# A fused attention and MLP block: k, q and half of fc1 in the logits' banks, residual and x1 on VectorE

## The chip, the core and the metric

The kernel runs on one core of a Trainium2 chip. The metric is device time in microseconds. Five engines work on their own instruction streams and meet at semaphores: TensorE multiplies into PSUM, VectorE and ScalarE read PSUM and SBUF, GpSimd reads and writes SBUF only, and SyncE's queue (SP) issues DMAs.

## The reference

The input x holds 64 sequences of 64 tokens of 256 features, with one row of conditions for each sequence. Everything is fp32.

```python
ada = silu(c) @ W_ada + b_ada
shift_msa, scale_msa, gate_msa, shift_mlp, scale_mlp, gate_mlp = split(ada, 6)
h = modulate(ln(x), shift_msa, scale_msa)
x = x + gate_msa * attn(h, W_qkv, b_qkv, W_proj, b_proj)      # 16 heads of 16
h = modulate(ln(x), shift_mlp, scale_mlp)
x = x + gate_mlp * (gelu(h @ W_fc1 + b_fc1) @ W_fc2 + b_fc2)  # 256 -> 1024 -> 256
# second layer: emb from quantised conditions and weights
out = rmsnorm(x, rms_weight) * (1 + scale) + shift
```

## The kernel before

The 4096 tokens are cut into 8 tiles of 512 (8 sequences). Turn t works on the attention of tile t, on the MLP of tile t - 1 and on the last norm and store of tile t - 2. `turns` unrolls turns 0 and 1, loops over 2 to 6, and ends with turn 7 and with turn 8, which has the MLP of the last tile alone. Matrices are split into a high and a low part, and `product` takes three matmuls for each chunk (high by high, high by low, low by high). The order on each engine is written out in `body`, and each engine obeys only its own order and the semaphores.

TensorE in a turn from 2 on: v0, v1, k0, k1, q0, q1 (each a bank of 512 columns), the transposes h2_0 and h2_1 of the normalised rows `hn` of the MLP tile, the logits s0 (for the maxima), the second half fc2_1 of the last tile's fc2, s1, fc1_0 and fc1_1, turn_max(0), fc1_2 to fc1_4, turn_max(1), fc1_5 to fc1_7, the transposes h1 of the next tile, the logits sT0, three chunks of fc2_0, the sums den0, sT1, num0, a chunk of fc2_0, den1 and num1 (pv), the rest of fc2_0, and the projection proj0 and proj1.

PSUM has eight banks: four of the logits (`lg`), two of the ring `gemm` (`gb`) and two of the ring `misc` (`tb`). A `Ring` (line 47) hands its banks out in the order of a list of names, and whoever fills a bank waits until the holder before it has been emptied (`wait(pe, *gemm.free(...))`, in `columns_out`). ScalarE empties k with two instructions (`queries_keys`, line 933) and q with one (937); `gelu` (959, 961) makes the high part and the whole value of fc1, and VectorE's `rest` (1299) the low part. s0 waits for q's banks.

VectorE in a turn: half of the values (`lower_values`, 1343 and 1345), the statistics of x1 (1137 to 1148), two of the four blocks of `hn` (1187; ScalarE makes the other two in its own `normalised`, 911, with a negated mean from GpSimd, 1654), the modulation of h2 (1154), the first maxima (1305), the low part of hT2 (`remainder`, 1163), fc2_1 out of its bank (`rows_in`, 1168), `parts(0)` (1316 to 1322: three parts of the maxima for turn_max), the second maxima, `parts(1)`, the first `rest`, the next tile's norm, the other rests, and, at the end, the attention's quotients (`attended`, 1268 to 1287), its low part (1356) and `gated` (1364), which multiplies the projection by its gate and empties proj0 and proj1. v0 and v1 of the next turn wait for those banks.

GpSimd: the power for the reciprocal root (1623), gate and addition of the tile before (`gate_and_add`, 1639 and 1641), the shift of the columns (1630), x_res = x + gated bias (1749), small steps and row shifts of the last norm, and at the turn's end x1 = x_res + o by halves (1775). In turns 0 and 1 it also makes the low parts of W1 and W2 (`weight_remainder`, 1647).

SP: loads of the gates (`gates`, 428: one DMA for each half of the partitions with two vectors, the gated bias and the gate), of the next x, and of the modulation vectors, the stores, and the vectors of the MLP; each waits for the last reader.

## Time and profile before

| | |
|---|---|
| median of 3 runs | 446.75 us (446.7 to 446.94) |
| profiled execution | 447.53 us, its span 445.7 us |
| TensorE busy | 407.8 us (92%) |
| VectorE busy | 341.5 us (77%) |
| ScalarE busy | 266.1 us (60%) |
| GpSimd busy | 192.0 us (43%) |
| mean granted TensorE clock | 0.986 |

The span goes from the first to the last instruction on the engines; what is left of an execution's time lies around it. Turns start with the first matmul of v0: turn 1 at 50.89 us, turn 2 at 104.56, turn 4 at 204.35, turn 7 at 354.17, and turn 8 at 406.26. Matmuls overlap in the records: one of 512 columns is shown with about 0.4 us and the next starts 0.23 us after it. An instruction's duration includes the time for which it is held after it was issued. What stands in brackets at a line's end is the idle time before it and the instruction that ended it.

### The profile page before, as it was taken

Reading aid. Unit: us, or ns where it says so; the run is one execution under the profiler, and the core shown is the slowest. Engines: PE = TensorE matmul, PEld = TensorE weight load, DVE = VectorE, ACT = ScalarE, POOL = GpSimd, SP = SyncE. Lnnn points to the kernel's source line nnn. Section 1 sums busy time; section 2 is a strip of 40 time slices with the busy share of each in tenths; the row PEclk is TensorE's granted clock in tenths of the full one; section 3 lists DMA queues with packets and bytes.
Section 4 is the critical chain, followed back from the end, with each engine's and each line's share of the span. In section 5 each row is a group of like instructions: output and inputs, shape, how many; then the busy total and the mean of one; then the engine's idle time right before and its main releaser. Section 6 shows DMA issues by size and latency. Waiting matters only on the chain.

```text
span 445.7 us, 12880 instructions
## 1 busy us (share of the span) xinstructions
PE 407.8 (92%) x5282; PEld 338.3 (76%) x5282; DVE 341.5 (77%) x650; ACT 266.1 (60%) x443; POOL 192.0 (43%) x166
## 2 busy tenths in 40 slices
PE   3879777999999999999999999999999999979794
PEld 3567655688877878778878878778878878759794
DVE  4997779966697668966797668965797578746995
ACT  1477363664568474875578474865578465852671
POOL 3243354122835156332835155333835255214572
PEclk9999996999999999999999999999999999999898
DMA  8861430037200741038100741038100840086011
GB/s 260 253 145 69 120 85 0 12 76 147 48 23 26 168 96 47 19 87 180 42 5 24 166 96 47 24 90 172 47 0 24 175 89 1 25 180 133 0 49 47
DMA packets 25180, 36.69 MB, mean 82 GB/s; under 512 B 5952, under 2 KB 15616, under 8 KB 24896
## 3 DMA queue, kind: packets, MB, share of 16 engines
q1 hardware_dynamic: 23072, 34.97, 32.5%
q10 hardware_dynamic: 2080, 1.32, 1.1%
q8 instruction: 21, 0.34, 0.3%
q14 instruction: 7, 0.06, 0.0%
HBM read 31.50 MB, written 4.78 MB: 81 GB/s over the span
## 4 chain that ended last, share of the span: by engine, by line
PE 63%; DVE 15%; ACT 13%; issue 4%; POOL 2%; DMA 1%; POOLq 0%; ACTq 0%; DVEq 0%; SPq 0%
PE gb L545 21%; PE tb L545 9%; ACT pT L949 6%; PE tb L575 5%; PE lg L599 4%; PE lg L602 4%; PE gb L575 4%; PE lg L545 3%; DVE st L1137 3%; DVE nmax L1305 2%; PE lg L656 2%; PE gb L656 2%; PE gb L530 2%; POOL rs L1623 2%; PE lg L664 1%
## 5 line engine op out<-in xcount | busy, mean ns | idle before, releaser
L959 ACT ACTIVATE gT_hi<-gb,b1T 128x512 fp32r<-128x512 f32 x56 | 38.6, 690 | 52.6 <-PE gb L545 48.6
L1623 POOL TENSOR_TENSOR rs<-ve,halves 128x4 f32<-128x4 f32 (+1 forms) x17 | 18.8, 1108 | 79.3 <-DVE ve L1148 76.4
L545 PE MATMUL gb<-hT_hi,W_hi 128*128 128x512 f32 x112 | 48.6, 434 | 4.2 <-issue 3.5
L1630 POOL TENSOR_TENSOR whole<-hS,mod 128x512 f32<-128x512 f32 x30 | 36.5, 1239 | 28.2 <-DVE hS L1154 17.5
L545 PE MATMUL gb<-hT_lo,W_hi 128*128 128x512 f32 x112 | 45.3, 405 | 0.0
L1775 POOL TENSOR_TENSOR x<-x_res,hn 128x512 f32<-128x512 f32 x14 | 17.8, 1296 | 63.1 <-DVE hn L1364 63.1
L545 PE MATMUL gb<-hT_hi,W_lo 128*128 128x512 f32 x112 | 44.9, 401 | 0.0
L1163 DVE TENSOR_TENSOR hT_lo<-whole,hT_hi 128x512 fp32r<-128x512 f32 x30 | 30.2, 1039 | 11.9 <-ACT hT_hi L983 11.8
L1305 DVE TENSOR_REDUCE nmax<-lg 128x32 f32<-128x2048 f32 x16 | 36.6, 2285 | 3.6 <-PE lg L602 3.6
L1299 DVE TENSOR_TENSOR gT_lo<-whole,gT_hi 128x512 fp32r<-128x512 f32 x56 | 38.4, 709 | 0.7 <-ACT whole L961 0.7
L961 ACT ACTIVATE whole<-gb,b1T 128x512 f32<-128x512 f32 x56 | 38.1, 681 | 0.0
L1684 POOL TENSOR_TENSOR xo<-xo,vec 128x512 f32<-128x512 f32 x14 | 21.6, 1544 | 34.1 <-DVE xo L1328 34.1
L949 ACT ACTIVATE pT<-lg 128x2048 f32<-128x2048 f32 x16 | 30.1, 1883 | 8.7 <-PE lg L599 8.6
L575 PE MATMUL tb<-W_hi,gT_hi 128*128 128x256 f32 x112 | 33.6, 300 | 0.0
L545 PEld LDWEIGHTS gb<-hT_hi,W_hi 128*128 128x128 f32 x112 | 21.6, 192 | 15.8 <-ACT whole L961 6.8
L599 PEld LDWEIGHTS lg<-qk 32*128 32x128 f32 x1024 | 31.6, 187 | 0.5 <-issue 0.2
L545 PE MATMUL tb<-W_hi,gT_hi 128*128 128x256 f32 x112 | 32.0, 286 | 0.0
L575 PE MATMUL tb<-W_hi,gT_lo 128*128 128x256 f32 x112 | 31.4, 280 | 0.0
L575 PE MATMUL tb<-W_lo,gT_hi 128*128 128x256 f32 x112 | 31.4, 280 | 0.0
L545 PE MATMUL tb<-W_lo,gT_hi 128*128 128x256 f32 x112 | 31.4, 280 | 0.0
L545 PE MATMUL tb<-W_hi,gT_lo 128*128 128x256 f32 x112 | 31.3, 280 | 0.0
L599 PE MATMUL lg<-qk 32*128 32x64 f32 x1024 | 30.8, 267 | 0.1
(216 smaller groups left out, 1247.4 us busy)
## 6 DMA issues: line engine op xcount, KB each, us to landing
vec<-scr SPq DMA_DIRECT2D x14, 768.0 KB, 6.7
gate<-scr SPq DMA_DIRECT2D x16, 512.0 KB, 6.2
out_rows<-xo SPq DMA_DIRECT2D x14, 256.0 KB, 2.2
x_in<-in_x SPq DMA_DIRECT2D x6, 512.0 KB, 3.6
vec<-in_w_fc SPq DMA_DIRECT2D x2, 1024.0 KB, 12.6
qk<-scr SPq DMA_DIRECT2D x2, 768.0 KB, 13.3
stage<-in_w_qkv SPq DMA_DIRECT2D x1, 768.0 KB, 7.0
x_in<-in_x ACTq DMA_DIRECT2D x1, 512.0 KB, 4.3
```

Of the source, the lines that this page charges most:

```text
L545: last = mm(dst, stationary(a, k), moving(b, k), start=(k == 0 and n == 0), stop=(k == chunks - 1 and n == len(PAIRS_HI_LO) - 1))
L575: last = mm(bank[:, s * D:(s + 1) * D], src[a][:, k, tok:tok + P], w[b][:, k, 0:D], start=(k == 0 and s == 0 and n == 0), stop=(k == chunk ...
L599: last = mm(lg[:, i, tk], both, qall[strip, c, tk], start=False, stop=True, skip_group_check=True)
L949: nc.scalar.activation(pT[:, c * NI:(c + 1) * NI, :], lg[:], ACT.Exp).then_inc(*logit.signal_emptied(f"sT{c}", t))
L959: nc.scalar.activation(gT[0][:, j, :], gemm.bank(n, t)[:], ACT.Gelu_apprx_tanh, bias=b1T[:, j:j + 1])
L961: nc.scalar.activation(whole[:, j % WHOLE, :], gemm.bank(n, t)[:], ACT.Gelu_apprx_tanh, bias=b1T[:, j:j + 1]).then_inc(*gemm.signal_emptie ...
L1163: v.tensor_tensor(dst[1][:, c, :], hw[:, c, :], dst[0][:, c, :], ALU.subtract).then_inc(ready, 1)
L1299: v.tensor_tensor(gT[1][:, j, :], whole[:, j % WHOLE, :], gT[0][:, j, :], ALU.subtract).then_inc(g_ready, 1)
L1305: v.tensor_reduce(nmax[:, c, :, :], lg[:].rearrange("p i (b m) -> p i b m", b=NB), AX.X, ALU.max, negate=True).then_inc(*logit.signal_empt ...
L1623: g.tensor_tensor(dst, src, halves[:, 0:src.shape[1]], ALU.pow).then_inc(ready, 1)
L1630: g.tensor_tensor(hw[:, c, :].rearrange("p (b n) -> p b n", b=NB), hS[:, c, :].rearrange("p (b n) -> p b n", b=NB), mod[:, c, :].unsqueeze ...
L1684: g.tensor_tensor(xo[:, s, :], xo[:, s, :], vec2[:, s, 2, :], ALU.add).then_inc(y_ready, 1)
```

## The change

A second view on the logits' four banks, the ring `quad`, holds k0, k1, q0, q1 and fc1_2 to fc1_5 from turn 1 on. `holder` says which ring a name belongs to. k0 waits for the last turn's `pv` to be emptied, s0 for the four banks of k and q, fc1_2 for s1's maxima, and sT0 for fc1_2 to fc1_5. v0, v1, h2, the other fc1 products, den0, num0 and the projection stay in `gemm`.

VectorE takes the additions of x1 into `gated`, half by half, and x_res as `kept`; GpSimd loses both. The statistics of x1 stand ahead of the values, and VectorE normalises all four blocks: ScalarE's `normalised` and GpSimd's negated mean are gone. `parts(0)` stands ahead of `rows_in`. ScalarE's squares follow the rounding of hT2, and GpSimd's first `gate_and_add` follows the shift of the columns. The gates' load is cut in two, `gate0_in` for the gated bias, loaded a turn ahead behind `kept`, and `gate1_in` for the gate; x is loaded behind `kept`. In turn 0 the second W1 remainder on GpSimd waits for `parts(0)` and in turn 1 the W2 remainders wait for s1; ScalarE empties q1 ahead of the second W1 copy; the matmuls of the projected bias follow k0, their operands are made ahead of the modulation, and the third remainder of W_qkv ahead of the gated bias.

```diff
-                    ["v0", "v1", "k0", "k1", "q0", "q1", "h2_0", "h2_1", *fc1_names, "den0", "num0", "proj0",
+                    ["v0", "v1", "h2_0", "h2_1", "fc1_0", "fc1_1", "fc1_6", "fc1_7", "den0", "num0", "proj0",
...
+        quad = Ring([lg[:, i, :] for i in range(NI)], [sem(f"quad_filled{i}") for i in range(NI)],
+                    [sem(f"quad_emptied{i}") for i in range(NI)],
+                    ["k0", "k1", "q0", "q1", "fc1_2", "fc1_3", "fc1_4", "fc1_5"], {-1: ("",)}, {0: [], TILES: []})
+        def holder(name, t):
+            return quad if name in quad.order and not (isinstance(t, int) and t == 0) else gemm
...
+            def gate_rows(tile, which, there):
                 for h in range(2):
-                    sp.dma_start(gate1[h * SEQ:(h + 1) * SEQ, :, :, :],
-                                 row(scr_v, tile)[h, :, 0:2, :].partition_broadcast(SEQ)).then_inc(gate1_in, 16)
+                    sp.dma_start(gate1[h * SEQ:(h + 1) * SEQ, :, which, :],
+                                 row(scr_v, tile)[h, :, which, :].partition_broadcast(SEQ)).then_inc(there, 16)
...
+                gate_rows(0, 0, gate0_in)
+                gate_rows(0, 1, gate1_in)
                 sp.wait_ge(w1_ready, KC)
                 sp.dma_start(W2_32, w_fc2).then_inc(fc2_weights_in, 16)
...
+                sp.wait_ge(hn1_ready, NS)
+                sp.wait_ge(x_res_ready, 1)
+                gate_rows(1, 0, gate0_in)
+                sp.dma_start(x_in[:], x_v[2]).then_inc(x_in_ready, 16)
...
-                    sp.wait_ge(x_res_ready, t)
                     for n in ("proj0", "proj1"):
                         sp.wait_ge(*gemm.emptied(n, u))
-                    gates(t)
+                    gate_rows(t, 1, gate1_in)
...
-                        sp.wait_ge(x_res_ready, t + 1)
-                    sp.dma_start(x_in[:], row(x_v, t + 1)).then_inc(x_in_ready, 16)
+                    sp.wait_ge(x_res_ready, t + 1)
+                    if not (isinstance(t, int) and t == 1):
+                        sp.dma_start(x_in[:], row(x_v, t + 1)).then_inc(x_in_ready, 16)
+                    gate_rows(t + 1, 0, gate0_in)
...
+                ring = holder(name, t)
+                if ring is gemm:
+                    wait(pe, *gemm.free(name, t))
+                elif name == "k0":
+                    pe.wait_ge(*logit.emptied("pv", t - 1))
+                elif name == "fc1_2":
+                    pe.wait_ge(*logit.emptied("s1", t))
+                product(ring.bank(name, t)[:], lambda a, k: w[a][:, k, col:col + P], lambda b, k: src[b][:, k, :], KC
+                        ).then_inc(*ring.signal_filled(name, t))
...
+                if name == "sT0" and holder("q0", t) is quad:
+                    for j in range(2, 6):
+                        pe.wait_ge(*quad.emptied(f"fc1_{j}", t))
...
+                if holder("q0", t) is gemm:
+                    pe.wait_ge(*gemm.emptied(f"q{c}", t))
+                elif name == "s0":
+                    for n in ("k0", "k1", "q0", "q1"):
+                        pe.wait_ge(*quad.emptied(n, t))
...
                     columns_by_chunk("k0", D)
+                    biased_projection()
                     pe.wait_ge(w_ready, 2)
                     columns_out("q0", t, Wqkv, 0, hT1)
...
-            def normalised(t):
-                act.wait_ge(ln2_shift, t + 1)
-                for s in (0, 1):
-                    nc.scalar.activation(hn[:, s, :], x1[:, s, :], ACT.Identity, bias=nm2[:, s:s + 1],
-                                         scale=rs2[:, s:s + 1]).then_inc(hn2_ready, 1)
...
                     queries_keys("k1")
+                    queries_keys("q1")
                     nc.scalar.copy(mlp_splits[1][1][0], mlp_splits[1][0]).then_inc(w1_hi, 1)
-                    queries_keys("q1")
...
-                if mlp:
-                    normalised(u)
-                if attn:
                     queries_keys("q0")
                     queries_keys("q1")
+                if mlp:
+                    rounded(hT2[0], hw2, hw2_ready, u * KC, hT2_hi)
                 if late:
                     squares(w, 0)
-                if mlp:
-                    rounded(hT2[0], hw2, hw2_ready, u * KC, hT2_hi)
...
+            def kept(t):
+                wait_x(dve, t)
+                dve.wait_ge(gate0_in, (t + 1) * 32)
+                v.tensor_tensor(x_res[:], x_of(t)[:], gate1[:, :, 0, :], ALU.add).then_inc(x_res_ready, 1)
...
                     dve.wait_ge(gate1_in, (t + 1) * 32)
+                    dve.wait_ge(x_res_ready, t + 1)
+                    if mlp:
+                        dve.wait_ge(x1_kept, u + 1)
                     for k, n in enumerate(("proj0", "proj1")):
+                        s = slice(2 * k, 2 * k + 2)
                         dve.wait_ge(*gemm.filled(n, t))
-                        v.tensor_tensor(o[:, 2 * k:2 * k + 2, :],
-                                        gemm.bank(n, t)[:].rearrange("p (s f) -> p s f", s=2),
-                                        gate1[:, 2 * k:2 * k + 2, 1, :], ALU.mult
-                                        ).then_inc(*gemm.signal_emptied(n, t))
+                        v.tensor_tensor(o[:, s, :], gemm.bank(n, t)[:].rearrange("p (s f) -> p s f", s=2),
+                                        gate1[:, s, 1, :], ALU.mult).then_inc(*gemm.signal_emptied(n, t))
+                        dve.wait_ge(*gemm.emptied(n, t))
+                        v.tensor_tensor(x1[:, s, :], x_res[:, s, :], o[:, s, :], ALU.add).then_inc(x1_ready, 1)
...
                     v.tensor_tensor(Wp[1][:], Wp32, Wp[0][:], ALU.subtract).then_inc(w_ready, 1)
+                    kept(0)
                     attended(0)
...
                 if attn:
+                    dve.wait_ge(x1_ready, (u + 1) * 2)
+                    statistics(u, x1, st2, mv2, ve2, ln2_step)
                     lower_values("v0")
                     lower_values("v1")
                 if mlp:
-                    dve.wait_ge(x1_ready, (u + 1) * 2)
-                    statistics(u, x1, st2, mv2, ve2, nm2, ln2_step)
+                    normalised(u, range(NS), x1, mv2, rs2, ln2_rstd, hn2_ready)
+                if attn:
+                    kept(t)
                 if attn and not late:
                     magnitudes()
                 if mlp:
-                    normalised(u, (2, 3), x1, mv2, rs2, ln2_rstd, hn2_ready)
                     dve.wait_ge(mod2_in, (u + 1) * 16)
                     columns(gemm, ("h2_0", "h2_1"), t, mod2)
...
                     maxima(0)
                 if mlp:
                     remainder(u, hT2, hT2_hi, hw2, hT2_ready)
+                if attn:
+                    parts(0)
                 if late and attn:
                     rows_in(misc, "fc2_1", t, b2, mlp_rows[:, 2:4, :])
                 if attn:
-                    parts(0)
                     maxima(1)
...
                 if mlp:
-                    scale_and_shift(u, ln2_step, ve2, rs2, nm2, ln2_rstd, ln2_shift)
+                    pool.wait_ge(ln2_step, (u + 1) * 3)
+                    power(ve2[:], rs2[:], ln2_rstd)
+                if mlp and attn and not late:
+                    pool.wait_ge(mods_out, 32)
+                if mlp:
+                    shift_columns(u, mod2, mod2_in, [gemm.emptied(n, t) for n in ("h2_0", "h2_1")], hw2, hw2_ready)
+                if attn and not mlp:
+                    weight_remainder(mlp_splits[0], 0, w1_hi, w1_ready)
+                    pool.wait_ge(nparts_ready, 1)
+                    weight_remainder(mlp_splits[1], 1, w1_hi, w1_ready)
+                    next_rstd(t)
+                    next_columns(t)
+                if attn and not late and mlp:
+                    pool.wait_ge(*logit.filled("s1", t))
+                    weight_remainder(mlp_splits[2], 0, w2_hi, w2_ready)
+                    weight_remainder(mlp_splits[3], 1, w2_hi, w2_ready)
                 if late:
                     pool.wait_ge(vec2_in, (w + 1) * 32)
                     pool.wait_ge(x1_kept, w + 1)
                     gate_and_add(0, w, misc.emptied("fc2_0", u), mlp_rows, vec2[:, :, 0, :], mlp_gated, xo, xo,
                                  x2_ready)
-                if mlp and attn and not late:
-                    pool.wait_ge(mods_out, 32)
-                if mlp:
-                    shift_columns(u, mod2, mod2_in, [gemm.emptied(n, t) for n in ("h2_0", "h2_1")], hw2, hw2_ready)
-                if attn and not mlp:
-                    weight_remainder(mlp_splits[0:KC], w1_hi, w1_ready)
-                    next_rstd(t)
-                    next_columns(t)
-                if attn and not late and mlp:
-                    weight_remainder(mlp_splits[KC:], w2_hi, w2_ready)
-                if attn:
-                    wait(pool, x1_ready, t * 2)
-                    wait_x(pool, t)
-                    pool.wait_ge(gate1_in, (t + 1) * 32)
-                    g.tensor_tensor(x_res[:], x_of(t)[:], gate1[:, :, 0, :], ALU.add).then_inc(x_res_ready, 1)
-                if late:
                     mean_square(w, 0)
...
-                if more:
-                    pool.wait_ge(x_res_ready, t + 1)
-                    if mlp:
-                        pool.wait_ge(x1_kept, u + 1)
-                    for k, n in enumerate(("proj0", "proj1")):
-                        s = slice(2 * k, 2 * k + 2)
-                        pool.wait_ge(*gemm.emptied(n, t))
-                        g.tensor_tensor(x1[:, s, :], x_res[:, s, :], o[:, s, :], ALU.add).then_inc(x1_ready, 1)
```

## Rows read from the trace of the kernel before

**Rows 1.** Stretch (turns 1, 4), us, busy PE, PEld, DVE, ACT, POOL, clock, DMA share, GB/s.
```profile
50.90:104.56 53.66, 46.70 (x606) 36.81 (x607) 43.65 (x82) 30.21 (x44) 17.89 (x12) 0.94 0.24 53
...
204.35:254.28 49.93, 49.18 (x649) 40.50 (x649) 38.33 (x75) 32.12 (x52) 23.07 (x20) 1.00 0.33 76
```

**Rows 2.** Order of time, TensorE's matmuls of turn 4: start, us, what, idle before.
```profile
210.04 0.39 PE L545 MATMUL gb<-hT_hi,Wqkv_lo 128*128 128x512 f32 x1
210.54 0.50 PE L545 MATMUL gb<-hT_hi,Wqkv_hi 128*128 128x512 f32 x1
...
213.24 0.39 PE L545 MATMUL gb<-hT_hi,Wqkv_lo 128*128 128x512 f32 x1
213.98 1.23 PE L530 MATMUL gb<-idn,hn 128*128 128x128 f32 x8 [0.36 <-ACT qk L937]
...
226.35 0.48 PE L545 MATMUL gb<-hT_hi,W_hi 128*128 128x512 f32 x1
...
234.15 0.50 PE L545 MATMUL gb<-hT_hi,W_hi 128*128 128x512 f32 x1
```

**Rows 3.** The same view, ScalarE, turn 4.
```profile
209.04 2.88 ACT L933 ACTIVATE qk<-gb,bk_s,par_s 128x512 f32<-128x512 f32 x4 [0.77 <-PE gb L545]
...
213.26 1.25 ACT L937 ACTIVATE qk<-gb,bqk 128x512 f32<-128x512 f32 x2
```

**Rows 4.** The same view, VectorE, turn 4.
```profile
203.60 1.39 DVE L1364 TENSOR_TENSOR hn<-gb,gate 128x512 f32<-128x512 f32 x2 [0.49 <-PE gb L575]
206.09 0.42 DVE L1343 COPY v<-gb 64x256 f32<-64x256 f32 x1 [1.09 <-PE gb L545]
...
208.75 1.41 DVE L1137 BATCH_NORM_STATS2 st<-x 128x6 f32<-128x256 f32 x4
...
218.60 2.40 DVE L1163 TENSOR_TENSOR hT_lo<-whole,hT_hi 128x512 fp32r<-128x512 f32 x2
...
223.03 1.30 DVE L1318 TENSOR_TENSOR nmax<-nmax,nparts 128x32 f32<-128x32 f32 x1
...
225.66 2.28 DVE L1305 TENSOR_REDUCE nmax<-lg 128x32 f32<-128x2048 f32 x1
...
233.07 1.38 DVE L1187 TENSOR_SCALAR hn<-x_in,mv,rs 128x256 f32<-128x256 f32 x4
```

**Rows 5.** The same view, GpSimd, turn 4.
```profile
210.93 1.01 POOL L1623 TENSOR_TENSOR rs<-ve,halves 128x4 f32<-128x4 f32 x1 [4.01 <-DVE ve L1148]
...
217.44 2.41 POOL L1749 TENSOR_TENSOR x_res<-x_in,gate 128x1024 f32<-128x1024 f32 x1
```

**Rows 6.** The same view, turn 0: GpSimd, then VectorE, then TensorE.
```profile
23.02 4.69 POOL L1647 TENSOR_TENSOR W_lo<-vec,W_hi 128x1024 fp32r<-128x1024 f32 x2 [7.83 <-ACT W_hi L1011]
...
43.62 2.38 POOL L1749 TENSOR_TENSOR x_res<-x_in,gate 128x1024 f32<-128x1024 f32 x1
...
25.36 2.38 DVE L1316 CAST nparts<-nmax 128x32 bf16<-128x32 f32 x1
...
43.70 2.85 DVE L1268 SCALAR_TENSOR_TENSOR stage<-stage 128x512 f32<-128x512 f32 x1
...
48.70 0.39 PE L575 MATMUL gb<-Wp_hi,hT_hi 128*128 128x256 f32 x1 [2.78 <-DVE hT_lo L1356]
```

**Rows 7.** The same view, turn 1: GpSimd, then VectorE, then TensorE.
```profile
64.17 5.10 POOL L1647 TENSOR_TENSOR W_lo<-vec,W_hi 128x1024 fp32r<-128x1024 f32 x2
...
65.10 4.72 DVE L1163 TENSOR_TENSOR hT_lo<-whole,hT_hi 128x512 fp32r<-128x512 f32 x2
69.74 2.35 DVE L1316 CAST nparts<-nmax 128x32 bf16<-128x32 f32 x1
...
69.92 0.77 PE L545 MATMUL gb<-hT_hi,W_hi 128*128 128x512 f32 x1 [3.48 <-issue]
```

**Rows 8.** Busy time by stretch (columns as in the first group), turn 1.
```profile
69.90:74.30 4.40, 4.38 (x10) 3.50 (x11) 4.30 (x5) 1.27 (x2) 2.15 (x1) 0.50 0.00 0
```

**Rows 9.** Order of time, VectorE, start of the last turn.
```profile
409.42 0.69 DVE L1444 TENSOR_TENSOR x<-x_res,hn 128x512 f32<-128x512 f32 x1
```

79 lines of the change are left out of this document (33 added, 46 removed).

## The prediction

> **What bounds the kernel now.** I read the busy time by turn first, then TensorE's order of instructions in one steady turn, then the engines that end its gaps, then the two opening turns. A steady turn takes 49.93 us and TensorE is busy for 49.18 us of it at full clock, with VectorE at 38.33, ScalarE at 32.12 and GpSimd at 23.07 [rows 1]. So the six turns 2 to 7 are bound by TensorE's stream, and a change there can win only the gaps in it. Turn 1 takes 53.66 us with TensorE busy for 46.70 at a granted clock of 0.94: there is slack to win. Turn 0 and the head take 50.90 us.
>
> Gaps in a steady turn: from the first of these twelve matmuls of q0 and q1 at 210.54 to the last at 213.24 there are eleven spacings in 2.70 us, 0.245 each. The last matmul of k1 starts at 210.04, the first of q0 at 210.54: 0.255 us more than one spacing, a wait for ScalarE to empty k0's bank. The last of q1 starts at 213.24, the transposes (h2_0) at 213.98: 0.495 us more, and ScalarE's q instruction is named [rows 2]. From fc1_2 at 226.35 to fc1_7 at 234.15 there are 30 matmuls, 7.35 us at 0.245, and one turn_max of about 0.24 us (an estimate: one matmul spacing); 0.2 us is left for the waits of five products on the two-bank ring [rows 2]. These come to 0.95 us a turn.
>
> **Banks for k, q and fc1_2 to fc1_5 (turns 1 to 7).** k0, k1, q0, q1 get a bank of the logits' each, so q0 no longer waits for k0, and h2_0 no longer waits for q's bank (it reuses v0's). That gives 0.255 + 0.495 = 0.75 us if nothing comes late instead. Two things could. First, hn2_ready. Second, s0 now waits for all four emptied banks. ScalarE's four k instructions take 2.88 us from 209.04 and the two q ones 1.25 [rows 3]: 4.1 us from k0's filling. q1 is filled at about 213.2 and emptied 0.7 later (half of 1.25 and a start), at 213.9; with the transposes starting at 213.23, s0 comes up 1.16 later (an estimate: eight transposes at about half a 512-column matmul's spacing and their start), at 214.4. Spare: 0.5 us.
>
> **x1 and the statistics on VectorE.** At the end of a turn gated() starts at 203.60 and takes 1.39 us for two halves, 0.70 each [rows 4]. An addition of x_res, 128x512 from SBUF, costs 0.69 us in the last turn, where the same order already stands [rows 9]. Half by half: 0.70 + 0.69 + 0.70 + 0.69 = 2.8 us with small gaps, so x1 is ready at 206.5. proj0's bank is free at 204.3 as before, so v0 starts unchanged; proj1's is free about 0.7 us later, at 205.7, and v1 needs it 12 matmuls of 256 columns, half of 0.245 us each, after v0's start at 204.35, at 205.8. I cost it at nothing; if that cover of 0.1 us fails, it costs up to 0.6 us a turn. The statistics then start at 206.5 in place of 208.75 [rows 4], 2.2 us earlier; GpSimd's power comes to 208.7 to 209.8 in place of 210.93 to 211.94 [rows 5]. Meanwhile VectorE copies the values, four of 0.42 us [rows 4], done at about 210.2. Their banks are v0's and v1's, and only h2_0 and h2_1 wait for them. Four normalisations cost 1.38 us [rows 4]: hn is ready at 211.6. TensorE wants it at 213.2. Spare: 1.6 us, so the two ScalarE normalisations, GpSimd's negated-mean product and the latter's handshake go from the path and nothing takes their place.
>
> **x_res on VectorE (kept).** GpSimd's instruction of 2.41 us on 128x1024 goes [rows 5]. No row shows it on VectorE: from below, two 128x512 additions at 0.69, 1.4 us, from above GpSimd's 2.41. I take 1.4, nearest in engine and kind. It stands after the normalisations, 211.6 to 213.0, where h2_0 is not yet there (its modulation started at 214.67 before, and will at about 213.9): hidden with 0.9 us, and still just hidden at 2.41 with a delay of 0.1. On SP, x_in and the first gate rows now wait for x_res_ready: that comes at 213.0, earlier than the 219.9 at which GpSimd's instruction ended [rows 5]; the gate load is cut into two of half the size, one turn ahead of its use. On this queue the stores wait behind them, and they do not get later. Cost nothing.
>
> **What that frees.** GpSimd's reads held VectorE: hT_lo at 218.60 took 2.40 us for two of 0.65 while GpSimd's x_res ran to 219.85 [rows 4, 5], and a 32-column subtraction at 223.03 took 1.30 us [rows 4]. Now gate_and_add(0), two instructions of 1.3 us, follows the shift of columns, so hT_lo is held about as long, but not needed until s1 has run (TensorE still has fc2_1 in between). parts(0) now stands ahead of the wait for fc2_1. The second maxima, at 225.66 before [rows 4], starts as soon as s1 is filled, about 222.6, and takes 2.3 us: emptied at 224.9. This is a new wait for TensorE: fc1_2 takes a logits bank, and wants it at 226.35 - 0.75 = 225.6. Spare: 0.7 us. Then fc1_2 to fc1_7 run through without ring waits, 0.2 us more gained. What follows (h1, sT0, exp, fc2, proj) moves with fc1_7, as ScalarE's chain of gelu, squares, table load and exp hangs on it.
> Bounds of a steady turn: gain 0.4 us (v1 or s0 late by half) to 1.2 (transposes gain too). I take 1.05, slightly over the 0.95 of the gaps, for the mid-transposes' wait. Six turns: 6.3 us.
>
> **Turn 0.** GpSimd's two W1 remainders ran 23.02 to 27.7, and a VectorE cast at 25.36 lasted 2.38 us behind the second one [rows 6]. The second now waits for parts(0): 2.2 us gained on VectorE. But s1 must come first. q1's bank empties before the W1 copy, so s1 starts when the first maxima end (25.3) and ends at 26.4; its maxima then run 26.5 to 28.8 and not to 30.6. That is 1.8; the earlier bias links bring 0.2, the projection of the bias behind k0 costs nothing (q0 0.3 later, but k1 waits for ScalarE). Then the newton step at 43.70 lasted 2.85 us, held by x_res on GpSimd (43.62, 2.38) [rows 6]; free it costs 0.69: 2.15 us. TensorE waited 2.78 us at 48.70 for this chain [rows 6], so it is passed on. kept(0) falls where VectorE waited for the inverse, and delays the first quotient by 0.4 at most, ahead of num0: nothing. Sum 1.85 + 2.15 = 4.0 us; from 2.5 to 4.5.
>
> **Turn 1.** W2's remainders ran 64.17 to 69.27 and x_res behind them; hT_lo took 4.72 us from 65.10, the cast at 69.74 another 2.35, and TensorE idled 3.48 us before fc1_0 at 69.92 [rows 7], and then ran for 4.40 us at a granted clock of 0.50, the lower of its two levels (1.2 GHz) [rows 8]. Now the remainders wait for s1. hT_lo is free (1.3 us), but parts(0) follows at the very time s1 is filled: I expect each remainder (2.35) to hold one of its four steps, so parts(0) ends 2 x 2.35 + 0.6 = 5.3 us after hT_lo's end. Before, from 65.10 to the end of parts(0) (69.74 + 2.35 + 0.6 = 72.7) there were 7.6 us; now there are 1.3 + 5.3 = 6.6. With the 0.75 us of the banks ahead of it, as in a steady turn, 1.7 us are gained. fc1_2 starts at the second maxima's end, as it did, and from there VectorE's queue sets the turn (quantised, rests, embedding). A second spell of half clock stays possible there; VectorE has its own chain as cover.
> The rule of the Trainium skill (SBUF — State Buffer, "Who interferes with whom"): a VectorE instruction with two SBUF inputs and a GpSimd one that reads SBUF exclude each other for the whole instruction, and the one issued first wins, while a tensor_reduce never contends. The long rows above agree (2.38 for a cast, 4.72 for two subtractions; the maxima keep 2.29). By it alone, if parts(0) were issued whole before the remainder, the hold would be nothing, which is the second case below.
>
> **Sum.** 4.0 + 1.7 + 6.3 = 12.0 us. The profiled execution's span is 445.7 and its own time 447.53: 435.5. The median shown, 446.75, is 0.78 below that execution, so 434.7 for the median. What a measurement here can tell from no change is 0.2%, 0.9 us.
>
> **The rivals.**
> A, parts(0) in turn 1 is through before the remainders: second maxima 4.3 us earlier, 430.4. For it: both start within a tenth. Against it: the alternation at 65.10. Chance 0.10.
> B, no gain in steady turns: v1's bank or s0's four banks eat the 1.05: 441.0. For it: spares of only 0.1 and 0.5 us. Against: s0's wait is for an engine whose queue has shrunk. Chance 0.13.
> C, the opening turns give nothing, since the moved GpSimd work holds other VectorE steps: 440.7. Chance 0.08.
> D, slower: fc1_2 waits for the second maxima. If VectorE's added 3.5 us a turn (2 x 0.69, 1.4, 2 x 0.35) leave them where they were, they end at 227.94, against 225.6: 2.34 us a turn, 14.0 in six: 448.7 with the other gains, and up to 13.2 more (462) if each gap brings a spell like that of [rows 8], where 4.40 us at half clock lose 2.2. It ends slower than before from 2.2 us of wait a turn. Against: the added steps fall in VectorE's idle time. Chance 0.05.
> The case that k and q in the new banks bring nothing because ScalarE's queue is the limit is part of B: that queue needs 4.1 us for k and q, the products need 5.8.
>
> **How the numbers follow.** The forecast, 434.7, has 0.64 (431.5 to 438.5 by its bounds). The range 431.0 to 441.0 takes in the forecast's, B and C and leaves out A and D. Faster by over 0.2% 0.93, within 0.02, slower 0.05.
>
> **What would show it.** Turns of 48.9 us; q0's first matmul 0.25 us after k1's last; h2 at 0.25 after q1's; fc1_2 behind turn_max with no gap; s1's maxima 3 us earlier; v0 of turn 1 at about 46.9 (50.89 before) and of turn 2 at 98.9 (104.56); the newton step of turn 0 at 0.69. Wrong: a gap before fc1_2 named after VectorE's maxima, or before v1 named after gated, or GpSimd's W2 remainder over fewer VectorE steps.

## The result, and the profile after

The changed kernel takes 431.74 us (median of 4 runs, 430.78 to 434.17), against 446.85 for the kernel before on the same chip (4 runs, 446.7 to 447.14): a ratio of 0.967, 95% interval 0.963 to 0.971. The forecast was 434.7 with a range of 431.0 to 441.0. The total lies within the range, but the parts of the sum don't agree with it: two were twice or more too small, and one, the largest for a single turn, did not come. That they add up to a total inside the range is in part luck.

| | before | after | difference | forecast |
|---|---|---|---|---|
| profiled execution, span | 445.7 us | 429.9 us | -15.8 | -12.0 |
| start of turn 1 | 50.89 | 50.66 | -0.23 | -4.0 |
| turn 1 | 53.67 | 49.06 | -4.61 | -1.7 |
| turns 2 to 6, each | 49.92 | 47.80 | -2.12 | -1.05 |
| turns 7 and 8 | 91.53 | 91.17 | -0.36 | -1.05 |
| VectorE / GpSimd busy | 341.5 / 192.0 | 345.6 / 149.2 | | |

The view by windows of the kernel after, for turn 1, turn 4 and turn 7 (columns as in [rows 1]):

```profile
50.66:99.72 49.06, 44.68 (x607) 36.78 (x607) 43.16 (x86) 29.21 (x42) 12.05 (x8) 0.97 0.21 46
195.29:243.07 47.78, 47.28 (x648) 40.56 (x649) 39.42 (x79) 31.06 (x50) 17.31 (x16) 1.00 0.32 77
338.73:391.70 52.97, 47.88 (x640) 41.21 (x641) 33.10 (x60) 29.96 (x48) 15.36 (x15) 0.97 0.37 82
```

A steady turn is still TensorE's, 47.28 of 47.78 us busy. That is 1.90 us less busy time than in [rows 1] for the same matmuls, so most of what went had been counted as work and not as gaps. The length of a steady turn repeats closely: it is 47.76 to 47.82 us in the traces of the changed kernel and of the six kernels below that differ from it only in the opening or the last turns, so that turn lengths tell more here than the medians of whole runs. TensorE's order in turn 4, to be read against [rows 2]:

```profile
198.26 0.40 PE L559 MATMUL lg<-hT_hi,Wqkv_hi 128*128 128x512 f32 x1
...
203.50 0.39 PE L559 MATMUL lg<-hT_hi,Wqkv_lo 128*128 128x512 f32 x1
203.74 0.49 PE L544 MATMUL gb<-idn,hn 128*128 128x128 f32 x3
...
215.33 0.40 PE L559 MATMUL gb<-hT_hi,W_lo 128*128 128x512 f32 x1
215.78 0.47 PE L559 MATMUL lg<-hT_hi,W_hi 128*128 128x512 f32 x1
```

From k0 at 198.26 to the last matmul of q1 at 203.50 there are 23 spacings in 5.24 us, 0.228 each, and h2_0 follows 0.24 later. fc1_2 at 215.78 follows fc1_1 at 215.33 with only the first turn_max between them (0.45 us from one start to the next). VectorE in the same turn (against [rows 4]):

```profile
197.33 1.41 DVE L1159 BATCH_NORM_STATS2 st<-x 128x6 f32<-128x256 f32 x4
...
201.04 1.38 DVE L1207 TENSOR_SCALAR hn<-x,mv,rs 128x256 f32<-128x256 f32 x4
202.34 1.22 DVE L1217 TENSOR_TENSOR x_res<-x_in,gate 128x1024 f32<-128x1024 f32 x1
...
212.80 2.29 DVE L1331 TENSOR_REDUCE nmax<-lg 128x32 f32<-128x2048 f32 x1 [0.45 <-PE lg L631]
```

hn is done at 202.4, 1.3 us before TensorE takes it at 203.74; the second maxima end at 215.09, 0.7 us before fc1_2 starts. The new waits have about the spares that the prediction gave them (1.6 and 0.7). `kept` costs 1.22 us.

A part of the gain stands where no bank wait was taken away. The product fc2_1, the same 48 matmuls of 256 columns into the ring `misc`, and s1 behind it, before and after:

```profile
216.28 0.39 PE L545 MATMUL tb<-W_hi,gT_hi 128*128 128x256 f32 x1
222.11 1.21 PE L602 MATMUL lg<-qk 32*64 32x128 f32 x64
...
205.89 0.39 PE L559 MATMUL tb<-W_hi,gT_hi 128*128 128x256 f32 x1
211.56 1.21 PE L631 MATMUL lg<-qk 32*64 32x128 f32 x64
```

It took 5.83 us and takes 5.67: its matmuls follow each other at 0.117 us before and 0.114 after, at a granted clock of 1.00 in both. Inside products of 512 columns, with no wait between, the spacing is 0.232 to 0.235 before and 0.228 to 0.230 after.

### The profile page after: what moved, and what is told of

The parts are those of the page before. It is cut to its first block, busy times and chain, and to the rows that moved or that the text cites. A ratio compares the mean times of both kernels' runs of the same rounds, so it can differ in the third digit from the quotient of the medians.

```text
span 429.9 us, 12862 instructions
## 1 busy us (share of the span) xinstructions
PE 397.0 (92%) x5282; PEld 340.2 (79%) x5282; DVE 345.6 (80%) x679; ACT 258.8 (60%) x429; POOL 149.2 (35%) x137
## 4 chain that ended last, share of the span: by engine, by line
PE 67%; DVE 13%; ACT 11%; issue 4%; POOL 3%; DMA 1%; POOLq 0%; ACTq 0%; SPq 0%; DVEq 0%
PE lg L559 15%; PE gb L559 13%; PE tb L559 9%; ACT pT L974 6%; PE tb L595 6%; PE lg L631 4%; PE lg L628 4%; PE gb L595 4%; PE lg L679 2%; PE gb L679 2%; DVE nmax L1331 2%; PE lg L687 2%; ACT L1119 1%; DMA qk<-in_w_ada 1%; DVE hn L1395 1%
## 5 line engine op out<-in xcount | busy, mean ns | idle before, releaser
L1325 DVE TENSOR_TENSOR gT_lo<-whole,gT_hi 128x512 fp32r<-128x512 f32 x56 | 42.8, 787 | 0.8 <-ACT whole L986 0.8
L1711 POOL TENSOR_TENSOR xo<-xo,vec 128x512 f32<-128x512 f32 x14 | 21.7, 1551 | 42.4 <-DVE xo L1354 42.4
L1183 DVE TENSOR_TENSOR hT_lo<-whole,hT_hi 128x512 fp32r<-128x512 f32 x30 | 27.7, 954 | 8.2 <-ACT hT_hi L1008 7.9
L559 PE MATMUL lg<-hT_hi,W_hi 128*128 128x512 f32 (+1 forms) x88 | 32.1, 364 | 0.2 <-DVE hT_lo L1514 0.2
L559 PE MATMUL lg<-hT_lo,W_hi 128*128 128x512 f32 (+1 forms) x88 | 30.9, 351 | 0.0
L559 PE MATMUL lg<-hT_hi,W_lo 128*128 128x512 f32 (+1 forms) x88 | 30.7, 349 | 0.0
L984 ACT ACTIVATE gT_hi<-gb,b1T 128x512 fp32r<-128x512 f32 x28 | 19.3, 688 | 17.8 <-PE gb L559 15.9
L1001 ACT COPY v<-gb 64x256 f32<-64x256 f32 x28 | 10.3, 368 | 28.4 <-PE gb L559 28.2
L1008 ACT CAST hT_hi<-whole 128x512 fp32r<-128x512 f32 x28 | 16.8, 618 | 15.2 <-POOL whole L1664 15.2
L1673 POOL TENSOR_TENSOR pT<-pT,vec 128x512 f32<-128x512 f32 x14 | 18.0, 1288 | 22.7 <-DVE pT L1188 22.7
```

What stands on the lines that cost most here:

```text
L559: last = mm(dst, stationary(a, k), moving(b, k), start=(k == 0 and n == 0), stop=(k == chunks - 1 and n == len(PAIRS_HI_LO) - 1))
L984: nc.scalar.activation(gT[0][:, j, :], ring.bank(n, t)[:], ACT.Gelu_apprx_tanh, bias=b1T[:, j:j + 1])
L1183: v.tensor_tensor(dst[1][:, c, :], hw[:, c, :], dst[0][:, c, :], ALU.subtract).then_inc(ready, 1)
L1325: v.tensor_tensor(gT[1][:, j, :], whole[:, j % WHOLE, :], gT[0][:, j, :], ALU.subtract).then_inc(g_ready, 1)
L1673: g.tensor_tensor(rows, rows, gate[:, s, :], ALU.mult).then_inc(gated, 1)
L1711: g.tensor_tensor(xo[:, s, :], xo[:, s, :], vec2[:, s, 2, :], ALU.add).then_inc(y_ready, 1)
```

## Where turn 0 and turn 1 differ from the forecast

In turn 0: first one line of before, VectorE's step that quantises the conditions. Then after: VectorE's wait for the matmuls of the projected bias, the first lines of GpSimd and VectorE that meet, the first maxima, s1, the window around it, and the newton step.

```profile
21.12 0.34 DVE L1256 TENSOR_SCALAR xo<-xo,cst 64x256 f32<-64x256 f32 x1
...
19.12 0.68 DVE L1266 TENSOR_TENSOR vec<-lg,pT 64x512 f32<-64x512 f32 x1 [1.40 <-PE lg L741]
22.14 2.39 POOL L1681 TENSOR_TENSOR W_lo<-vec,W_hi 128x1024 fp32r<-128x1024 f32 x1 [6.78 <-ACT W_hi L1036]
22.26 2.41 DVE L1282 TENSOR_SCALAR xo<-xo,cst 64x256 f32<-64x256 f32 x1
25.35 2.29 DVE L1331 TENSOR_REDUCE nmax<-lg 128x32 f32<-128x2048 f32 x1
27.74 2.01 PE L631 MATMUL lg<-qk 32*64 32x128 f32 x64 [3.25 <-DVE nmax L1331]
27.00:34.00 7.00, 6.26 (x112) 5.66 (x116) 5.41 (x14) 2.01 (x5) 2.36 (x1) 0.55 0.89 232
45.60 0.69 DVE L1294 SCALAR_TENSOR_TENSOR stage<-stage 128x512 f32<-128x512 f32 x1
```

The newton step is at 0.69 us, as forecast (2.85 in [rows 6]). But GpSimd's first remainder, in [rows 6] at 23.02, now starts at 22.14, and meets a VectorE step that quantises the conditions (line 1282): 2.41 us for 64x256 elements, where the next two such steps take 0.28. Both had moved. The remainder starts 0.88 us earlier, since ScalarE's copy ahead of it, which before waited for its load until 21.90, now starts at 21.03. The VectorE step comes 1.14 us later (21.12 before): VectorE idles 1.40 us for the matmuls of the projected bias, which now stand behind k0. Before, it was through 1.6 us ahead of the remainder. The first maxima start at 25.35 and not at 23.04, and s1 waits 3.25 us for them. From 26.5 us, within that gap, to 33.3 TensorE gets the lower of its two clock levels (granted clock 0.50; s1's 64 matmuls take 2.01 us, 1.20 at full clock in e4_w1_waits). What the forecast had removed at one place came back at another.

In turn 1, after:

```profile
63.79 2.08 PE L631 MATMUL lg<-qk 32*64 32x128 f32 x64 [1.90 <-DVE nmax L1331]
64.00:66.00 2.00, 2.00 (x65) 1.67 (x54) 1.65 (x7) 1.10 (x1) 0.01 (x1) 0.51 0.00 0
65.99 4.74 POOL L1681 TENSOR_TENSOR W_lo<-vec,W_hi 128x1024 fp32r<-128x1024 f32 x2 [2.84 <-PE lg L631]
65.50 0.19 DVE L1348 TENSOR_TENSOR nparts<-nmax,nparts 128x32 bf16<-128x32 f32 x1
68.49 2.29 DVE L1344 TENSOR_TENSOR nmax<-nmax,nparts 128x32 f32<-128x32 f32 x1
```

The remainders wait for s1. s1 ran at half clock (the level lasts from 64.0 to 67.4) and took 2.08 us, so that parts(0) was over (65.69) before the first remainder began at 65.99. That is rival A in turn 1: no step of parts(0) held, one of parts(1) (2.29 us), and 4.6 us gained where 1.7 was forecast. TensorE still idles 1.00 and 1.20 us later in this turn, at 79.99 and 81.84, for steps at the end of VectorE's queue.

## Experiments: the two halves of the change alone

**Only the banks.** The ring `quad`, the waits that go with it and, in turn 1, TensorE's wait for the conditions ahead of k0 go into the kernel before; the order of work on VectorE, GpSimd and SP stays. Of its diff only the list of names is shown.

```diff
-                    ["v0", "v1", "k0", "k1", "q0", "q1", "h2_0", "h2_1", *fc1_names, "den0", "num0", "proj0",
+                    ["v0", "v1", "h2_0", "h2_1", "fc1_0", "fc1_1", "fc1_6", "fc1_7", "den0", "num0", "proj0",
...
```

> The kernel before with the bank change alone: k, q and fc1_2 to fc1_5 in the logits' banks, x1 and x_res still on GpSimd, the statistics behind the values. Theory (the banks pay only with the vector work moved): h2_0 now waits for hn, which came at 213.7 before, so 0.3 us of the 1.3 before the transposes is won; fc1_2 wants its bank at about 226.0, the second maxima end at 227.9, so 1.9 us are lost, and 0.7 us won on the ring behind it. Steady turn 50.8 us (49.93 before), a gap named after the maxima ahead of fc1_2, median about 452. Rival (the banks carry the gain by themselves): steady turn 47.8 to 48.5 us, median 435 to 440.

Measured: 453.08 us, ratio 1.013 (1.008 to 1.017), steady turns of 50.86 us: slower than before by over 1%, clear of the noise, as the theory on record had it (50.8 and about 452). In turn 4 (its own line numbers):

```profile
223.34 1.28 DVE L1341 TENSOR_TENSOR nmax<-nmax,nparts 128x32 f32<-128x32 f32 x1
224.65 1.32 DVE L1343 CAST nparts<-nmax 128x32 bf16<-128x32 f32 x1
...
226.12 2.29 DVE L1328 TENSOR_REDUCE nmax<-lg 128x32 f32<-128x2048 f32 x1
```

Two steps of parts(0) are held behind GpSimd, the second maxima end at 228.41, and fc1_2 starts at 228.46 after an idle time of 1.61 us named after them. It is rival D's mechanism, met when the rest of the change is absent.

**Only the work on VectorE** (k, q and all of fc1 back in the two-bank ring):

```diff
-                return quad if name in quad.order and not (isinstance(t, int) and t == 0) else gemm
+                return gemm
```

> The changed kernel with k, q and fc1 back in the two-bank ring, all else as changed. Theory: the ring's waits and the restarts behind them return (the twelve products take 0.017 us more per matmul and the waits 1.0 us), only the wait ahead of the transposes shrinks, since ScalarE no longer normalises between k and q. Steady turn 49.3 us, the openings as in the changed kernel (4.8 us earlier at turn 2), median about 439. Rival (the vector work carries the gain): steady turn 47.8 us and 432. Rival (it brings nothing but the openings): 49.9 and 442.

Measured: 457.0 us, ratio 1.019 (1.013 to 1.025), turns of 51.32 us. The theory on record fell, by 2 us a turn. In turn 4:

```profile
209.52 1.41 DVE L1159 BATCH_NORM_STATS2 st<-x 128x6 f32<-128x256 f32 x4
...
211.48 0.42 DVE L1369 COPY v<-gb 64x256 f32<-64x256 f32 x1
...
212.39 0.50 PE L559 MATMUL gb<-hT_hi,Wqkv_hi 128*128 128x512 f32 x1 [1.78 <-DVE v L1371]
```

With the statistics ahead of the values, VectorE copies the first value at 211.48, and k0, which here takes v0's bank, waits 1.78 us for that. The values may come late only because k no longer takes their bank. So the banks alone cost 0.94 us a turn, all the rest alone 1.40, and together they give 2.12: each removes the wait that the other would make. fc2_1 takes 5.66 us here and 5.83 with the banks alone: its closer matmuls come with this half and not with the banks. Which of its moves does it isn't shown.

**Only k and q in the new banks** (fc1_2 to fc1_5 back in the ring, the rest as changed):

```diff
-                    ["k0", "k1", "q0", "q1", "fc1_2", "fc1_3", "fc1_4", "fc1_5"], {-1: ("",)}, {0: [], TILES: []})
+                    ["k0", "k1", "q0", "q1"], {-1: ("",)}, {0: [], TILES: []})
...
```

> The changed kernel with fc1_2 to fc1_5 back in the two-bank ring, k and q in the logits' banks. Theory: the stretch from fc1_0 to the transposes goes back from 11.73 to 12.41 us, the stretch of k and q stays: steady turn 48.5 us, six turns 4.1 us longer, median about 436. Rival (fc1's banks matter little, the second maxima are the limit): 432.

Measured: 433.37 us (431.39 to 434.75), ratio 0.969 (0.964 to 0.973), turns of 48.29 us. fc1's banks are worth 0.51 us a turn. The whole run doesn't separate from the changed kernel's: its trace has only 1.80 us of the stall in turn 7 that is the subject further down, against 3.83. What a ring wait costs can be read here: the first two matmuls of a product on the ring,

```profile
219.01 0.40 PE L559 MATMUL gb<-hT_hi,W_lo 128*128 128x512 f32 x1
219.38 0.50 PE L559 MATMUL gb<-hT_hi,W_hi 128*128 128x512 f32 x1
219.71 0.39 PE L559 MATMUL gb<-hT_lo,W_hi 128*128 128x512 f32 x1
```

are 0.37 and 0.33 us behind the one before, against 0.23 between undisturbed ones: 0.14 us of waiting, and 0.10 more for the start behind it, which idle time alone doesn't show. The slower start isn't tied to a bank: in the changed kernel fc1_0, behind s1, has it too (212.69 to 213.03).

## Experiments: the orders inside the change

Three kernels undo one order each; all else is the changed kernel.

**Values first.** The statistics of x1 behind `lower_values`.

```diff
-                    dve.wait_ge(x1_ready, (u + 1) * 2)
-                    statistics(u, x1, st2, mv2, ve2, ln2_step)
                     lower_values("v0")
                     lower_values("v1")
+                    dve.wait_ge(x1_ready, (u + 1) * 2)
+                    statistics(u, x1, st2, mv2, ve2, ln2_step)
```

> The changed kernel with the statistics of x1 back behind VectorE's copies of the values, as before the change. Theory 1 (the spare is what the trace of after shows): hn was done at 202.3 and TensorE took it at 203.74, a spare of 1.4 us; the values that now stand ahead can only be copied once v0 and v1 are filled (about 198.3 for v1), so the statistics run at about 199.2 and not at 197.3, GpSimd's inverse and the normalisations 1.9 to 2.6 us later: the transposes h2 wait 0.5 to 1.2 us, a turn takes 48.3 to 49.0 us in place of 47.78, and the run 435 to 440. Theory 2: the values can be copied while x1 is still being added and the order is worth nothing: 47.8 us a turn, 431.7.

Measured: 436.88 us (433.26 to 439.08), ratio 0.974 (0.967 to 0.981), turns of 48.51 us, 0.73 more. hn comes at 206.12 to 207.50, and h2 starts at 207.56 after an idle time of 0.40. Theory 1 holds, at the low end of its bound. Of the 0.73 us, 0.55 stand ahead of h2 and 0.19 in fc2_1, which takes 5.85 us in these turns; in turn 3, where it takes 5.66, the turn has 48.36.

**x_res on GpSimd** in turns 2 to 7, behind the shift of the columns.

```diff
-                if attn:
+                if attn and not late:
                     kept(t)
...
+                if attn and late:
...
+                    g.tensor_tensor(x_res[:], x_of(t)[:], gate1[:, :, 0, :], ALU.add).then_inc(x_res_ready, 1)
```

> The changed kernel with the sum x_res (x plus the gated bias) back on GpSimd in turns 2 to 7, at its old place behind the shift of columns. Theory 1: its 2.4 us go ahead of gate_and_add(0), which then ends at about 212.5 in place of 210.1 in turn 4, so VectorE's parts(0) (four steps from 210.6 on) are held by 1.3 to 2.6 us, the second maxima end at 216.4 to 217.5 in place of 215.09, and fc1_2 (wanted at 215.78) waits 0.6 to 1.7 us: 48.4 to 49.5 us a turn, 436 to 443. Theory 2: the forecast's reading that x_res on VectorE is only moved work with a spare of 1.6 us at the other end: no change, 47.8 us a turn, 431.7.

Measured: 434.22 us (433.32 to 437.65), ratio 0.973 (0.966 to 0.979), turns of 48.53 us, 0.75 more. In turn 4:

```profile
207.57 2.40 POOL L1777 TENSOR_TENSOR x_res<-x_in,gate 128x1024 f32<-128x1024 f32 x1
208.63 3.58 DVE L1183 TENSOR_TENSOR hT_lo<-whole,hT_hi 128x512 fp32r<-128x512 f32 x2
212.14 1.25 DVE L1342 CAST nparts<-nmax 128x32 bf16<-128x32 f32 x1
216.92 0.50 PE L559 MATMUL lg<-hT_hi,W_hi 128*128 128x512 f32 x1 [0.53 <-DVE nmax L1331]
```

x_res and the gate's product behind it hold VectorE's two subtractions (3.58 us; 2.47 in the changed kernel, 1.28 undisturbed in turn 1), then the addition (1.60 us from 211.75) a cast of 32 columns, and fc1_2 waits for the second maxima. By turn lengths theory 1 holds; the total is 1.8 us below its bound, because turns 7 and 8 took 90.46 us here (92.62 in e5_w2_waits), with 2.27 us of the stall told below. The same element work costs 1.22 us on VectorE at a place where it waits anyway.

**parts(0) behind the rows of fc2_1**, its place before.

```diff
-                if attn:
-                    parts(0)
                 if late and attn:
                     rows_in(misc, "fc2_1", t, b2, mlp_rows[:, 2:4, :])
                 if attn:
+                    parts(0)
                     maxima(1)
```

> The changed kernel with parts(0) back behind the rows of fc2_1 on VectorE, as before the change. Theory 1: rival D in small: the rows are taken at 211.66 in turn 4, parts(0) follows at 212.4 and meets GpSimd's gate_and_add(1) (two instructions of 1.3 us from 212.43 on), which holds one or two of its steps, so that the second maxima start at 214.4 to 215.7 and end 216.7 to 218.0: fc1_2, wanted at 215.78, waits 0.9 to 2.2 us, 48.7 to 50.0 us a turn, 438 to 447. Theory 2: the spare of 0.7 us covers the four short steps, no hold: 47.8 to 48.0 us a turn, 431.7 to 433.

Measured: 441.31 us (437.58 to 443.67), ratio 0.984 (0.977 to 0.992), turns of 49.46 to 49.64 us, 1.7 to 1.9 more. In turn 4 two of the four steps are held,

```profile
215.04 1.29 DVE L1344 TENSOR_TENSOR nmax<-nmax,nparts 128x32 f32<-128x32 f32 x1
...
216.58 1.17 DVE L1348 TENSOR_TENSOR nparts<-nmax,nparts 128x32 bf16<-128x32 f32 x1
220.01 0.50 PE L559 MATMUL lg<-hT_hi,W_hi 128*128 128x512 f32 x1 [1.48 <-DVE nmax L1331]
```

and fc1_2 idles 1.48 us. Of the three orders this one moves least, four instructions of 0.2 us, and is worth the most: it takes them out of the way of GpSimd's gate and addition (215.00 to 217.71).

## Experiments: the opening turns

**The first W1 remainder later**, behind VectorE's conditions' steps:

```diff
+                    pool.wait_ge(prep, PREP_MOD2 - 2)
                     weight_remainder(mlp_splits[0], 0, w1_hi, w1_ready)
```

> The changed kernel with one wait more: in turn 0 GpSimd's first W1 remainder waits until VectorE has quantised the conditions, so that it cannot hold that step (2.41 us at 22.26). Theory (that hold delays the first maxima and s1 by 2.3 us and lets the clock fall): first maxima at 23.0 in place of 25.35, s1 at 25.3 in place of 27.74 and 1.2 us long in place of 2.0, v0 of turn 1 at 46.5 in place of 50.66; in turn 1 s1 may then be filled earlier and the W2 remainders hold parts(0), which takes back 2; median 427.5 to 430. Rival (something else sets turn 0): v0 of turn 1 stays at 50.7 and the median at 431.7.

Measured: 429.42 us (427.94 to 431.28), ratio 0.959 (0.954 to 0.964). Turn 1 starts at 47.51, 3.15 us earlier than in the changed kernel, and a microsecond later than expected. From its trace:

```profile
22.07 0.35 DVE L1282 TENSOR_SCALAR xo<-xo,cst 64x256 f32<-64x256 f32 x1
23.09 2.29 DVE L1331 TENSOR_REDUCE nmax<-lg 128x32 f32<-128x2048 f32 x1
25.49 1.20 PE L631 MATMUL lg<-qk 32*64 32x128 f32 x64 [1.18 <-DVE nmax L1331]
62.50:67.00 4.50, 4.50 (x21) 3.31 (x22) 3.84 (x4) 1.05 (x2) 3.82 (x2) 0.50 0.01 4
65.68 2.27 DVE L1344 TENSOR_TENSOR nmax<-nmax,nparts 128x32 f32<-128x32 f32 x1
```

The held step and the half clock of turn 0 are gone and the gap is down from 3.25 to 1.18 us, which shows where most of turn 0's missing 3.8 us went: the hold, and with it the gap and the clock. But turn 1 takes 49.98 us and not 49.06. Its spell at half clock lasts 6.8 us, from 61.7 to 68.5, against 3.4 in the changed kernel. parts(0) is through at 62.54, ahead of the remainder at 63.18, and not held, so that the loss which the theory allowed for came in another way.

**The W2 remainders apart** (besides): the first behind parts(0), beside the second maxima, the second behind the first gelu remainder.

```diff
-                    pool.wait_ge(*logit.filled("s1", t))
+                    pool.wait_ge(nparts_ready, t * KC + 1)
                     weight_remainder(mlp_splits[2], 0, w2_hi, w2_ready)
+                    pool.wait_ge(g_ready, u * FC + 1)
                     weight_remainder(mlp_splits[3], 1, w2_hi, w2_ready)
```

> The changed kernel with GpSimd's first remainder of W1 behind the conditions' steps (as e4_w1_waits) and, new, GpSimd's two remainders of W2 in turn 1 apart: the first waits for parts(0), so that it runs beside the second maxima, the second for the first of VectorE's gelu remainders. Theory 1: in turn 1 VectorE's held step (2.27 us at 65.68 in e4_w1_waits) lay on the path; without it turn 1 takes about 47.8 us in place of 49.98, and the run about 427.2. Theory 2: TensorE was busy there from 64 to 76 us, for half of that time at half clock, so the held step was hidden: turn 1 stays at 49.5 to 50 us unless the clock stays up, and the run at about 429.2.

Measured: 428.78 us (428.41 to 432.14), ratio 0.961 (0.955 to 0.967); turn 1 takes 47.48 us. No step of parts(0) or parts(1) is held (0.17 to 0.20 us each); a later step of 0.17 us is (0.74). Turn 1 lost its 2.5 us, but against e4_w1_waits that doesn't decide between the theories. The spell at half clock is shorter as well, 3.4 us (61.0 to 64.4) against 6.8. In both traces TensorE runs from fc1_0 on without an idle time until it waits for VectorE's embedding step:

```profile
79.02 0.66 PE L544 MATMUL tb<-idn,hn 128*128 128x128 f32 x4 [0.48 <-DVE xo L1454]
76.72 0.66 PE L544 MATMUL tb<-idn,hn 128*128 128x128 f32 x4 [0.48 <-DVE xo L1454]
```

The first line is of e4_w1_waits, the second of e5_w2_waits. It waits 0.48 us in each: TensorE, with the longer half clock, and VectorE, with the held step, were late by the same 2.3 us, so either alone would have kept most of the loss. The changed kernel is the better neighbour: its spell in turn 1 has the same 3.4 us, its parts(1) is held, and TensorE waits 1.00 and 1.20 us for VectorE where e5_w2_waits has only the 0.48. Its turn 1 is 1.6 us longer, which speaks for theory 1. The total is 1.6 us above theory 1: the two last turns took 92.62 us here, the next question.

## Experiments: the last two turns

In the changed kernel turn 7 has a stall that nothing on the engines explains: TensorE stops inside the second product pv, after 25 of its 64 matmuls. The resuming matmuls and the window around them:

```profile
383.89 0.76 PE L687 MATMUL lg<-pT,v 128*32 128x64 f32 x39 [3.83 <-issue]
384.00:388.00 4.00, 4.00 (x56) 3.91 (x55) 1.38 (x2) 1.57 (x2) 0.00 (x0) 0.61 1.04 220
```

In the trace of before the same place has 1.82 us. The steady turns don't have it: they run the loop's code, and in turns 4 to 6 no instruction load shows in the DMA view, while turns 7 and 8 are written out and their DMA view shows loads of 16 KB on a queue named instruction. The DMA view of the changed kernel for 376 to 384 us (queue and kind: packets, MB, share of 16 engines) has both:

```profile
q1 hardware_dynamic: 745, 1.79, 102.4%
q8 instruction: 1, 0.02, 1.1%
```

The data queue alone takes the whole of the 16 engines: SP's loads of vec2 and of last_vec are under way, each of them two DMAs of 768 KB (3 MB in all, twice what the expectations say). Three kernels move one or both behind pv, beginning with last_vec.

```diff
-                sp.wait_ge(*logit.filled("sT1", LAST))
+                sp.wait_ge(*logit.filled("pv", LAST))
                 for h in range(2):
                     sp.dma_start(last_vec[h * SEQ:(h + 1) * SEQ, :, :, :],
...
+                    if late and attn and not more:
+                        sp.wait_ge(*logit.filled("pv", LAST))
                     for h in range(2):
...
+                    half_power(0)
+                    half_power(1)
```

All three start from the kernel of e5_w2_waits, which was run again unchanged as e10_w2_again. The first wait alone is e9_late_vectors, both are e11_both_late, and e12_powers_first besides moves two `half_power` of GpSimd's last turn ahead of its `gate_and_add(0)`.

> The kernel of e5_w2_waits unchanged, as the neighbour on the same chip for e9_late_vectors: about 428.5, with turn 7's first pv product again held for about 3.8 to 4.1 us by 'issue'.

> As e5_w2_waits, and in the last turn SP issues the two loads of last_vec (768 KB, read only in the middle of turn 8) behind the product pv of turn 7 and not behind sT1. Theory 1: the wait of 3.8 to 4.1 us before pv's matmuls in turn 7 (1.8 in the trace of before), put down to issue, is TensorE's own instructions arriving late, because their load shares the DMA engines with this burst, which keeps all 16 busy: without it the wait falls to about 1.8 us or less, the spell at half clock behind it (0.72 and 0.50 of 384 to 388 us in the trace of after) goes too, and the run gains 2 to 3.5 us: 425 to 426.5. Theory 2: the stall belongs to the unrolled code of turn 7 and doesn't depend on the burst, or the first load of 768 KB (vec2) is enough for it: wait of 3.8 to 4.1 us as before, and 428.5, or slower if last_vec then comes late.

> As e9_late_vectors, and turn 7's own load of vec2 (768 KB) is issued behind pv of turn 7 too, so that no load of SP is under way while TensorE comes to the pv products. Theory 1: the rest of the wait put down to issue (2.41 us in e9_late_vectors) belongs to the first burst: it falls to 1 us or less and turns 7 and 8 together take at most 90 us in place of 90.91 (92.55 with both loads early), unless GpSimd, which read vec2 at 386.6 in e5_w2_waits, now waits for the landing at about 387 to 388. Theory 2: it belongs to the code itself, which turn 7 runs for the first time: 2.0 to 2.6 us stay, and turns 7 and 8 take about 91 us.

> As e11_both_late, and in the last turn GpSimd's two inverse roots of the last tile's statistics stand ahead of its gate_and_add(0), which waits for vec2. In the trace of e11_both_late the wait put down to issue was gone, yet turns 7 and 8 took 91.02 us: VectorE waited 4.61 us for the inverse root, which stood behind gate_and_add(0), which waited for vec2's landing, and TensorE idled 3.19 us before the transposes h2. Theory 1: that order gave the gain back; now the transposes start about 3.2 us earlier, turns 7 and 8 take about 87.8 us, and the run 423 to 424. Theory 2: vec2's late landing sets the end by another way (the previous tile's rows, its stores, or mod2, which lands behind vec2): 90 to 91 us and 426 to 427 as before.

| | wait by issue in turn 7 | turns 7 and 8 | time | ratio, interval |
|---|---|---|---|---|
| both loads early (e10) | 4.12 | 92.55 | 427.56 (425.07 to 429.9) | 0.952 (0.948 to 0.956) |
| last_vec behind pv (e9) | 2.41 | 90.91 | 427.96 (425.51 to 428.8) | 0.953 (0.949 to 0.956) |
| both behind pv (e11) | none | 91.02 | 426.87 (425.53 to 428.5) | 0.955 (0.949 to 0.961) |
| and the powers first (e12) | none | 90.06 | 426.34 (424.0 to 429.5) | 0.952 (0.947 to 0.956) |

The stall goes in two steps with the two loads, to nothing. The first step alone would prove little: the theory of e9 asked for 1.8 us or less, and kernels with both loads early have 1.80 (e3), 1.82 (before), 2.01 (e1) and 2.27 (e7) as well as 3.75 to 4.12. The instruction queue says more. Times of turn 7, from its first matmul:

| | 16 KB packet on q8 | second pv: stops, or is run | goes on |
|---|---|---|---|
| before | 42.6 to 42.8 | stops at 43.6 | 45.5 |
| changed kernel | 42.4 to 42.6 | stops at 41.3 | 45.2 |
| e10 | 42.6 to 42.8 | stops at 41.3 | 45.4 |
| e9 | 40.7 to 40.9 | stops at 41.3 | 43.7 |
| e11 | 37.1 to 37.3 | run from 40.8 | |
| e12 | 37.5 to 37.7 | run from 40.8 | |

In all twelve traces with the stall TensorE goes on 2.6 to 3.0 us after the packet of this place; in the two without it the packet is there over 3 us before pv. So TensorE waits for instructions, and both loads out of the way bring them some 5 us earlier. It also shows why the stall grew from before to after: TensorE comes to the place 2.3 us earlier in its turn, and the packet comes at nearly the same time. Why it does is open.

The time is another thing. In e9 the spell at half clock, which theory 1 let go, lasts 6.8 us as in e10 (378.2 to 385.0), and the median didn't move: theory 1 missed there in all its numbers. In e11 the gain was handed on, as its trace shows:

```profile
385.09 1.27 POOL L1675 TENSOR_TENSOR pT<-pT,vec 128x512 f32<-128x512 f32 x1 [17.58 <-DMA vec<-scr]
388.39 0.73 DVE L1496 TENSOR_SCALAR hn<-x,mv,rs 128x256 f32<-128x256 f32 x2 [4.61 <-POOL rs L1659]
389.18 1.12 PE L803 MATMUL gb<-idn,hn 128*128 128x128 f32 x4 [3.19 <-DVE hn L1496]
```

GpSimd waits for vec2, the inverse root waits behind it, VectorE 4.61 us for that and TensorE 3.19 for VectorE; the stretch behind runs at half clock for 10 us (388.4 to 398.7). In e12 the first transposes start 53.05 us after turn 7's start in place of 56.40, the 3.3 us that theory 1 expected. But TensorE then idles 3.36 us for the second half of hn, and a clock of 0.59 and 0.56 follows from 392 to 400: at the end 0.96 us of it is left, and the time is the one that theory 2 gave, though not for its reason. The medians of the four don't separate, and the same kernel gave 0.961 and 0.952 on two chips, so a microsecond here is told by the trace alone.

The Trainium skill (Runtime: NRT & Kernel Launch, "Instruction fetch mechanics") says that each engine's instructions are refilled in blocks of 16 KiB over a DMA queue of its own, and that the cost of this is mostly hidden. The size agrees with the trace on the queue q8 (21 packets, together 0.34 MB, in the whole of the changed kernel: 16 KB each), but not on a second instruction queue, q14 (7 packets, 0.06 MB, 8 to 9 KB each); "hidden" doesn't hold while data loads fill the DMA engines: 1.8 to 4.1 us with both loads ahead of the stretch, none with both behind it.

The best pair of numbers, e12 with 0.952 (0.947 to 0.956), is faster than the changed kernel with 0.967 (0.963 to 0.971), though the two weren't run side by side, and one kernel moved by 0.009 between two chips. The traces bear it out in the opening: turn 2 starts at 99.72 us in the changed kernel and at 94.04 and 95.64 in e10 and e12. e10, without the last turns' edits, is as good.

## Why the prediction was right or wrong

- **Sum.** 12.0 us forecast, 15.8 in the spans. Inside the range by errors of both signs, and so in part by luck: +3.8 in turn 0, -2.9 in turn 1, -5.4 in turns 2 to 6, +0.7 at the end. The direction, and the mechanism of the steady turns, were right. Rival C's sum should read 440.4 (434.7 + 5.7) and not 440.7.
- **Banks for k and q** ("0.255 + 0.495 = 0.75"): right mechanism, size wrong. From k0 to h2_0 1.16 us went (6.64 to 5.48). I took 0.245, the mean spacing over q0 and q1, as the undisturbed one. It held the slow start behind q0's wait (0.34) and a smaller one of q1 (0.27). Away from these the spacing was 0.232 before and is 0.228 now, and a start behind a wait costs 0.10 more.
- **fc1's banks** (0.2): 0.51 a turn by e3_kq_only, by the same error.
- **The rest of a steady turn**: fc1_0 to h1 went from 12.41 to 11.73 us, s0 to s1 from 6.97 to 6.79, h2 to s0 from 1.16 to 1.03. The stretch s0 to s1 has no bank in it that changed: these 0.18 us are fc2_1's closer matmuls, a term that the sum didn't have and whose cause is open. My bound of 1.2 for a steady turn was too low for both reasons, the 0.245 and this.
- **Spares** (forecast, then measured): hn 1.6 (1.3), second maxima 0.7 (0.7), v1's bank 0.1 (no gap before v1), s0 0.5 (no idle time named), and the cost of `kept` 1.4 (1.22): right, or nearly. e6, e7 and e8 show that each was small: an order undone costs 0.73, 0.75 and 1.8 us a turn.
- **Rival B** falls (the steady turns gained). **Rival C**, "the moved GpSimd work holds other VectorE steps", came true in turn 0 and not in turn 1. The step that failed is "1.85", with what it rests on: the first remainder was taken to stay where it was (23.02; it came at 22.14), and "the projection of the bias behind k0 costs nothing" left out that VectorE waits 1.40 us for it. Both put VectorE's step beside the remainder, which held it for 2.41 us, and the first maxima came 2.3 us later and not at the same time.
- **Newton step** (2.15): right by itself at 0.69, but its 2.15 us went into the delay from the start of the same turn.
- **Turn 1** ("each remainder to hold one of its four steps"): wrong, and it went as in rival A. The margin was 0.3 us (65.69 to 65.99), and s1 had taken 0.9 us longer than at full clock; that it would have failed at full clock is argued, not tried. In e4_w1_waits parts(0) escapes too, by 0.6 us, again with s1 prolonged (it ends 2.4 us after its start, with 0.60 us put down to issue in it). e5_w2_waits gets it by order, in 47.5 us.
- **Rival D**, slower: absent in the changed kernel, real in its halves (e1, e8). Its price was 2.34 us a turn; 1.61 and 1.48 of idle time were measured, and neither brought the half clock that its upper price allowed for.
- **Turns 7 and 8**: the sum gave turn 7 the steady gain and left the stall by issue out, although the row of before had 1.82 us of it. It grew by 2.0, with half clock behind it, and ate the gain, since TensorE reaches the place earlier and its instructions don't come earlier; e3, with turns 0.5 us longer, had 1.80.
- **The Trainium skill's rule** (SBUF — State Buffer, "Who interferes with whom") agrees with the traces: the maxima kept 2.28 to 2.29 us in all fourteen, beside GpSimd's reads or not, and subtractions and casts of 32 columns were held until the GpSimd instruction ended. A cast has one input, so the two inputs that the prediction named don't cover it; the section counts casts in through their two-port modes. The sentence on who is issued first decided turn 1.

## What to carry to other kernels

Take a matmul's undisturbed spacing from a stretch with no bank wait in it, and add the slower start to each wait that goes. Before believing the gain of moving a GpSimd instruction, lay every VectorE step beside its new and its neighbours' new times: four steps of 0.2 us in the wrong place cost 1.8 us a turn, and half of a good change can be slower than none. In code that is run once, keep large loads away from the stretch in which an engine fetches new instructions, and see what then waits for the later loads.

## What was not expected of the hardware

- The start behind a short bank wait, or behind matmuls of another kind: the next matmul comes after 0.33 to 0.34 us in place of 0.23.
- The same 48 matmuls without a wait in 5.83 us in two kernels (before and e1) and in 5.65 to 5.67 in most others, at a granted clock of 1.00.
- TensorE waiting 1.8 to 4.1 us with "issue" as the reason, removed by moving two pairs of DMA loads, and ending 2.6 to 3.0 us after a packet on the instruction queue.
- Half clock moves with the gaps: at 26.5 to 33.3, 64.0 to 67.4 and 384.9 to 388.3 us in the changed kernel, at 61.7 to 68.5 in e4_w1_waits and at 392.7 to 399.5 in e12. Each began within or behind a stretch in which TensorE idled 1.9 to 3.8 us. Not every such idle time was followed by one: 2.23 us ahead of 400.02 in the changed kernel, 1.82 in turn 7 of before and the 1.61 of e1's steady turns weren't, while 2.23 us ahead of 414.62 in before were.
